# The five loads of an output-projection chunk, issued one every two steps instead of all in one step

### What does this kernel compute?

```python
x = x + attn_a(layernorm(x))      # softmax(q k' / 4 + alibi, causal) v, then Wo and bias
x = x + ffn(layernorm(x))         # top 2 of 8 experts on the first 1024 rows, bias on all
x = x + attn_b(layernorm(x))      # rotary q and k, softmax, v, then W_O
x = x + ffn(layernorm(x))
...
out = out.transpose(0, 2, 1, 3).reshape(b, l, d)      # heads side by side
return jnp.einsum('bld,ed->ble', out, Wo) + bo        # the output projection
```

### What was edited?

The job `bl` becomes five jobs, numbered by `i`, at steps `first`, `first + 2`, ... `first + 8`. The waits for the buffer stay with the first of them. `bm` stands at the later of its old step and `first + 10`. The bytes, the transfers and their sizes are the same, and the steps of `y`, `ba` and `bs` don't change.

```diff
         for c in range(NQ):
             y_at = [slot_step(k) for k in (Y_SLOTS if f is not None else Y_ALONE)[CH * c:CH * (c + 1)]]
-            out += [(max(y_at[0] - 20, free), ("bl", r, c, 0)), (y_at[0] - 10, ("bm", r, c, 0))]
+            first = max(y_at[0] - 20, free)
+            out += [(first + 2 * i, ("bl", r, c, i)) for i in range(BL_PIECES)]
+            out += [(max(y_at[0] - 10, first + 2 * BL_PIECES), ("bm", r, c, 0))]
             done = y_at[CH - 1] + 3
             free = done + (16 if routed(r, c) else 2)
...
+BL_PIECES = 5
...
                 elif kind == "bl":
                     n = NQ * f + c
-                    if c == 0:
+                    if c == 0 and i == 0:
                         sp.wait_ge(r_st, 16 * (f + 1))
-                    if n:
+                    if n and i == 0:
                         sp.wait_ge(job_mm, JOB_PLACE[("y", (n - 1) // NQ, (n - 1) % NQ, CH - 1)] + 1)
                         sp.wait_ge(x_done, 16 * n)
                         if n % NQ and routed(f, c - 1):
                             sp.wait_ge(xf_ready, CH * (c + (ly * FT // CW)))
                     cols = slice(c * QW, (c + 1) * QW)
-                    for k in range(KD):
-                        hs = slice(k * PAIRS, (k + 1) * PAIRS)
-                        sp.dma_start(o_sb[:, k, :], o_d[f % 2, hs, 0:DH, cols]).then_inc(bk_in, 16)
+                    k, what = divmod(i, 2)
+                    hs = slice(k * PAIRS, (k + 1) * PAIRS)
+                    if i == BL_PIECES - 1:
+                        sp.dma_start(xres, rows_of((x_in, x_a)[ly], b, c)).then_inc(bk_in, 16)
+                    elif what:
                         r = r_d[f % 2, hs, cols].rearrange("h (o n) -> h o n", o=1).broadcast_to([PAIRS, DH, QW])
                         sp.dma_start(rl[:, k, :], r).then_inc(bk_in, 16)
-                    sp.dma_start(xres, rows_of((x_in, x_a)[ly], b, c)).then_inc(bk_in, 16)
+                    else:
+                        sp.dma_start(o_sb[:, k, :], o_d[f % 2, hs, 0:DH, cols]).then_inc(bk_in, 16)
```

### What did one profiled run look like?

The page is one execution under the profiler, slowest core; times in us unless marked ns, Lnnn a source line. Parts: engine busy times, 40 slices in busy tenths (PEclk is TensorE's granted clock), DMA queues, the critical chain, the costliest instruction groups (busy, mean ns, idle before and its releaser), DMA issues.

```text
span 4073.7 us, 108041 instructions
## 1 busy us (share of the span) xinstructions
PE 3948.5 (97%) x42273; PEld 2447.9 (60%) x42273; DVE 2949.2 (72%) x3802; ACT 2775.4 (68%) x5702; POOL 934.8 (23%) x1610
## 2 busy tenths in 40 slices
PE   5999999999999999999999999999999999999998
PEld 3555555555555555557875555555555555558854
DVE  6788888888888887883048888887888878881075
ACT  2577777777777777774247777777777777773265
POOL 3111111111111233332014333333333322120020
PEclk8999999999999999999999999999999999999999
DMA  6222233323333344335553333333333333345522
GB/s 186 68 66 56 66 82 80 75 73 91 78 81 87 82 107 109 92 101 174 181 152 86 103 94 93 95 101 101 93 101 96 89 81 88 70 105 188 189 69 80
DMA packets 277996, 408.38 MB, mean 100 GB/s; under 512 B 64315, under 2 KB 192771, under 8 KB 264579
## 3 DMA queue, kind: packets, MB, share of 16 engines
q1 hardware_dynamic: 274414, 393.09, 36.1%
q0 software_dynamic: 3072, 8.39, 0.8%
HBM read 265.87 MB, written 123.31 MB: 96 GB/s over the span
## 4 chain that ended last, share of the span: by engine, by line
PE 89%; DVE 3%; ACT 3%; issue 2%; DMA 1%; SPq 1%; POOL 1%; ACTq 0%; DVEq 0%; POOLq 0%
PE ps_acc L1111 25%; PE ps_r L1050 18%; PE ps_p L1080 16%; PE ps_r L1147 6%; PE ps_p L1216 5%; PE ps_r L1229 5%; PE ps_r L1151 3%; ACT probs L936 3%; PE ps_r L1155 3%; PE ps_r L1055 2%; DVE part_max L1422 2%; PE ps_p L1074 2%; PE ps_p L1087 1%; PE ps_r L1140 1%; PE ps_r L1046 1%
## 5 line engine op out<-in xcount | busy, mean ns | idle before, releaser
L1422 DVE TENSOR_REDUCE part_max<-ps_p 128x2 f32<-128x1024 f32 (+3 forms) x2560 | 2622.4, 1060 | 628.4 <-PE ps_p L1080 460.0
L936 ACT ACTIVATE probs<-ps_r 128x512 f32<-128x512 f32 (+1 forms) x4608 | 2332.3, 574 | 674.1 <-PE ps_r L1050 419.5
L1050 PE MATMUL ps_r<-q_stack,k_stack 54*128 54x512 f32 (+3 forms) x5120 | 1376.5, 392 | 34.7 <-ACT probs L936 28.5
L1080 PE MATMUL ps_p<-k_stack,q_stack 52*128 52x512 f32 (+3 forms) x5120 | 1240.7, 424 | 46.8 <-DVE part_max L1422 24.9
L1111 PE MATMUL ps_acc<-probs,v_head 128*17 128x256 f32 x19456 | 1145.3, 361 | 1.8 <-ACT probs L936 1.6
L1050 PEld LDWEIGHTS ps_r<-q_stack,k_stack 54*128 54x128 f32 x5120 | 726.2, 187 | 266.4 <-ACT probs L936 218.8
L1111 PEld LDWEIGHTS ps_acc<-probs,v_head 128*17 128x17 f32 x19456 | 488.8, 97 | 466.1 <-issue 221.9
L1080 PEld LDWEIGHTS ps_p<-k_stack,q_stack 52*128 52x128 f32 x5120 | 559.8, 186 | 343.0 <-issue 188.8
L1502 DVE COPY xf<-ps_r 128x256 f32<-128x256 f32 x60 | 25.5, 424 | 401.8 <-PE ps_r L1229 401.8
L995 ACT ACTIVATE hid_f<-ps_p 128x256 f32<-128x256 f32 x240 | 92.2, 384 | 301.5 <-PE ps_p L1216 301.4
L889 POOL TENSOR_TENSOR bk<-bk,y_sb 128x256 f32<-128x256 f32 x104 | 76.3, 734 | 908.9 <-ACT y_sb L983 908.8
(11 more groups left out here) (143 smaller groups left out, 2354.7 us busy)
## 6 DMA issues: line engine op xcount, KB each, us to landing
probs<-w_dram SPq DMA_DIRECT2D x58, 1024.0 KB, 7.1
q_stack<-parts SPq DMA_DIRECT2D x378, 128.0 KB
k_stack<-parts SPq DMA_DIRECT2D x378, 128.0 KB
parts<-pa SPq DMA_DIRECT2D x128, 256.0 KB, 2.8
parts<-pb SPq DMA_DIRECT2D x128, 256.0 KB, 3.8
o_sums<-acc_sb SPq DMA_DIRECT2D x1008, 17.0 KB
swp<-tmp SPq DMA_DIRECT2D x128, 128.0 KB
bk<-recips SPq DMA_DIRECT2D x58, 256.0 KB
```

The lines of the kernel that those rows point to most:

```text
L936: act.activation(probs[:, at % PBUF, u, 0:w], block_bank(g, n, u)[:, 0:w], ACT.Exp)\
L1050: mm = pe.matmul(bank[:, col:col + QW - q0], ks[s][r, kb * P:(kb + 1) * P], qs[s][r, qt * QW + q0:(qt + 1) * QW], start=fresh, stop=True, ...
L1080: mm[u] = pe.matmul(banks[:, u, col:col + w], qs[s][r, qb * P:(qb + 1) * P], ks[s][r, kc * QW:kc * QW + w], start=fresh, stop=True, skip_g ...
L1422: mm = dve.tensor_reduce(part_max[:, :, qb, kc], ps_p[:, p1_banks(g, n), col:col + w], AX_X, ALU.max)
```

### How long did it take before?

| | |
|---|---|
| median of 3 runs | 4070.1 us (4065.85 to 4072.06) |
| the profiled execution's own time | 4075.54 us |
| its span in the profile | 4073.7 us |
| mean granted TensorE clock | 0.991 |
| TensorE busy | 3948.5 us, 97% |
| VectorE / ScalarE / GpSimd busy | 2949.2 / 2775.4 / 934.8 us |
| mean DMA rate | 100 GB/s |

### Faster or slower?

New time over old: 1.0123, so slower.

The changed kernel takes 4121.79 us (median of 6, 4111.44 to 4128.24) against 4070.77 us before (4065.85 to 4074.44): a ratio of 1.0123, 95% interval 1.0105 to 1.0142, or 51 us slower. The profiled execution's span grew by 58.7 us, from 4073.7 to 4132.4 us, and the mean granted clock fell from 0.991 to 0.981.

What follows compares the result with a forecast made beforehand. The prediction took TensorE to bound the kernel and summed 4070.1 us, less 1.5 for a shorter burst, plus 0.5 for small shifts, to about 4069 us, in a range of 4060 to 4079 us.

Steps and rivals of the forecast that it cites:

- the 0.5 us that the sum had for small shifts: Allowance of 0.5 us added to the kernel's time for small shifts, with nothing new expected to reach TensorE.
- That TensorE sets the end: Where the change acts, TensorE bounds the kernel: busy 3948.5 of 4073.7 us, with 89% of the last-ending chain.
- That the burst of five loads is on no path that counts: Five back-to-back issues at 588.8 us take 3.06 us of SyncE's queue, none of it on the path.
- the 1 to 2 us of gain that the sum had: A shorter burst would take 1 to 2 us off TensorE's 4.9 us of DMA waits for the maxima.
- Which chunks to look at: Tightest chunks were taken as those following a routed chunk, first projection 13 steps after first load; example 23.3 us.
- the prediction's own 11.7 + 5 + 2.8 = 19.5 us: In the example chunk, first load to scaling's end: eight steps of 1.46 us, 5 us landing, 2.80 us scaling.
- When the scaling starts: In the example chunk, scaling follows the fifth load's landing, takes 2.80 us and ends 3.8 us before the projection.
- When the fifth load goes: In the example chunk, it goes eight steps of 1.46 us after the first, at about 1600.5, landing 5 us later.
- the very chunk of the sum: The example chunk behind a routed one: first load at 1588.80, first projection at 1612.07 us, 23.3 us apart.
- The slower case that was named: Late scaling in four tight chunks stalls TensorE 5 us each, 20 us, about 4090 us; slower by over 0.2%: chance 0.14.

### Why was the prediction wrong?

The prediction was 4069 us, in 4060 to 4079 us; the kernel took 4121.79 us, and the 0.5 us that the sum had for small shifts came out as some 50. The main cause is an order, not a load: the scaling of the sums now stands later in GpSimd's in-order program. In each batch's first chunk it moved by four steps (places in the job list), in four batches behind a rotary split and a normalization's roots, and TensorE, busy 97% of the time, waited for it. With every scaling put back at its old step and the loads left spread, the kernel took 4089.06 us, 33 us less; with only the first chunks' put back, 4098.96 us, 23 us less. The last 17 us or so are the late loads in three chunks with little room. From the other side: with the loads left in their burst and only the first-chunk scalings moved, the kernel took 4103.78 us against 4068.58 us, 35 us more. With all scalings moved and the burst kept it took 4131.52 us against 4071.55 us.

- **That TensorE sets the end.** Right. Its busy time and idle time grew by 31.1 and 27.6 us, and that is the whole growth of the span.
- **That the burst of five loads is on no path that counts, so that spreading it brings nearly nothing.** Right for the scaling at its old place: with the loads spread wherever more than 13 steps were left, the ratio was 1.0007 (0.9997 to 1.0018), and the 1 to 2 us of gain that the sum had are not to be seen in it.
- **Which chunks to look at.** This step failed. The prediction searched for the tightest chunks by the steps between first load and first projection, found those with 13, and did not look at the first chunks with 16. But there the scaling had moved from step 22 to 26, across the split at 23 and the roots at 25. Among the chunks behind a routed one it also took the roomiest as its example, 23.3 us from first load to projection. There are three with 13 steps, not four, and in the kernel before the other two had 18.1 and 17.4 us; by the prediction's own 11.7 + 5 + 2.8 = 19.5 us they were already late.
- **When the scaling starts.** Failed with it: the sum took landing plus 2.80 us of scaling, as if GpSimd were free. In the changed kernel a first-chunk scaling started at 2618.55 us with no idle time before it, 14.6 us after its last load was issued; split and roots had held GpSimd since 2608.17 us. With the scaling at its old step, the same chunk's scaling began 6.9 us after that load's issue, so by an estimate the data was ready here over 7 us before it was used. Five of the seven waits have such a scaling, started without idle time, before them. The Trainium skill, Perfetto Trace Analysis, Tensor Engine Instruction (MATMUL, LD_WEIGHTS), says that ScalarE, VectorE and GpSimd take their instructions strictly first in, first out. By that rule work moved one place back waits for all that now stands ahead, and the trace agrees: the scaling came behind a split for whose input GpSimd had first stood idle for 9.67 us.
- **When the fifth load goes.** The term was mis-sized. Eight steps of 1.46 us gave 11.7 us behind the first load, and 5 us for landing. Measured, the fifth went 1606.34 - 1592.25 = 14.1 us behind the first in the very chunk of the sum, since SyncE's list has jobs in between, for which it waited 4.3 us for ScalarE there; and the first load itself led the projection by 20.6 us, no longer by 23.3. In the two chunks where GpSimd stood idle for the load, scaling began 5.7 and 12.0 us after its issue. Why the second took twice as long is open.
- **The slower case that was named.** It was late scaling in the tight chunks, 4 x 5 = 20 us. It is real: with the loads spread and the scaling left at its old place the kernel took 4089.06 us against 4071.55 us, 17 us more, with waits of 1.57, 5.01 and 8.70 us in three chunks. It was given too small a chance, and it is the smaller of the two causes. That 17 us lies near its 20 is partly luck: it counted four waits and no clock, and there are three waits of 15.3 us together and a slower clock behind them.
- **The clock.** No term was given for it, and it is over half of the growth of the span in the profiled execution, which at 4134.25 us was slower than each of the six timed ones. After each wait the granted clock fell to 0.50, which is 1.2 GHz of 2.4 GHz, and 31.1 us of the 58.7 us is TensorE being busy for longer with the same work. The Trainium skill, TensorE: Matmul & The Clock Gate, What's actually happening, says that the gate picks one of these two rates by how busy the engine has been recently. The trace agrees on the two rates and on the fall after idleness: the four matmuls of a projection tile took 2.07 or 2.08 us behind five of the seven waits and 1.13 us in the kernel before.

The two parts do not add up. Late scaling alone cost 60 us, spread loads alone 17 us, both together 51 us. The four first-chunk waits are 27.3 us with the burst and 12.4 us with spread loads, so spreading took 14.9 us off the waits that the late scaling caused. The traces of those two kernels show how: SyncE also issues the load that the rotary split needs, and with the five loads no longer in one block it issued that load 2.6 to 5.2 us earlier, measured against the time at which TensorE came to each of the four projections, 14.9 us in all. The split and the scaling behind it started earlier by about as much.

### What carries over to other kernels?

When a change gives a job a new step, list for each engine which jobs it crosses and what those wait for; the slack that counts ends in the engine's own order, not at the data's arrival. Read that slack in microseconds at every chunk: the same 13 steps were 23.3 us in one and 17.4 us in another. Loads may be strewn for free where slack is left, but the last of them inherits every wait of the issuing queue between, so look at the chunks with least slack one by one. When the bounding engine is 97% busy, a new wait costs more than its length: in the changed kernel 27.6 us of idle time came with 31.1 us of slower work, with all scalings late and the burst kept 32.0 us came with 15.4, and with only the first-chunk scalings moved 26.0 us with 10.6. The span grew by 1.4 to 2.1 times the new idle time. Each figure is from one trace, and in a kernel without such waits, as fast as the one before, TensorE was busy 7.3 us longer too, so the factor is rough.

### What did the runs show of the hardware?

- A wait of TensorE of 1.97 us (3064.4 to 3066.4 us) was followed by a granted clock of 0.50 for about 17 us, though TensorE was busy without a break from 3068 us on. Over the seven waits TensorE's longer busy time is 31.1 / 7 = 4.4 us each, more than this wait itself.
- In the kernel with the loads in their burst and only the first-chunk scalings late, a wait of 11.34 us was followed by 0.50 in the window from 2162 to 2168 us, and by 1.00 from 2174 us on. TensorE was at work again from 2165.8 us, so that stretch ended sooner than the one behind the short wait:

```profile
2156.00:2162.00 6.00, 0.00 (x0) 0.00 (x0) 0.00 (x0) 0.00 (x0) 4.57 (x18) 0.71 0.34 109
2162.00:2168.00 6.00, 2.19 (x10) 1.36 (x10) 0.00 (x0) 0.07 (x1) 5.50 (x7) 0.50 0.13 36
2168.00:2174.00 6.00, 5.82 (x76) 3.98 (x72) 3.43 (x5) 2.77 (x7) 3.51 (x5) 0.66 0.26 76
2174.00:2180.00 6.00, 5.93 (x58) 3.34 (x62) 5.66 (x10) 4.44 (x10) 0.61 (x1) 1.00 0.15 55
```

These are windows of that kernel: from and to, length, then busy time and instructions of TensorE, its weight loads, VectorE, ScalarE and GpSimd, then granted clock, DMA share and GB/s. VectorE and ScalarE are idle as well from 2156 to 2162 us; GpSimd alone works.

- But the length of a wait does not tell the length of the slow stretch. A wait of 3.02 us (to 1486.7 us) in the changed kernel was followed by 0.50 for only some 3 us, and one of 10.53 us (to 2169.7 us) in the kernel with the burst and all scalings late by 0.50 for some 16 us. What sets it stays open. The windows in which the clock rose, first of the changed kernel, then of the other:

```profile
1488.00:1490.00 2.00, 2.00 (x16) 1.06 (x15) 0.38 (x1) 0.43 (x2) 0.73 (x1) 0.50 0.00 0
1490.00:1492.00 2.00, 2.00 (x45) 1.51 (x42) 2.00 (x3) 1.42 (x3) 0.73 (x1) 0.92 0.04 8
```

```profile
2184.00:2186.00 2.00, 2.00 (x29) 1.14 (x28) 1.36 (x2) 1.00 (x3) 0.58 (x1) 0.53 0.26 96
2186.00:2188.00 2.00, 2.00 (x32) 0.85 (x21) 1.24 (x2) 1.40 (x4) 2.00 (x4) 1.00 0.02 5
```
